# A graph layer's node sum and router, moved from wide TensorE products to POOL additions and narrow fp32 products

**Profiler page.** One profiled execution on the slowest core, in us unless ns is written; L12 is line 12 of the kernel. 1 busy time (PEld: TensorE's weight loads), 2 busy tenths in 40 slices (PEclk: granted clock), 3 DMA queues, 4 the chain that ended last, 5 costly groups with the idle time before them and its releaser, 6 DMA issues.

```text
span 2352.3 us, 48535 instructions
## 1 busy us (share of the span) xinstructions
PE 2185.0 (93%) x14496; PEld 1696.0 (72%) x14496; DVE 1702.4 (72%) x4296; ACT 1639.9 (70%) x3876; POOL 1744.0 (74%) x3196
## 2 busy tenths in 40 slices
PE   5779999999999999999999999999999999998864
PEld 3557777777777777777777777777777777776653
DVE  4576858677686867768685867768686876868468
ACT  3676767676776767677676767777676766767357
POOL 3778878787777878777787878777787877778124
PEclk8989999999999999999999999999999999999987
DMA  5896584756657484665657475665748466564877
GB/s 180 270 292 213 149 250 135 245 160 191 194 158 226 142 259 135 206 189 184 196 148 253 132 242 162 192 193 158 227 142 264 131 202 190 184 188 144 323 284 288
DMA packets 212900, 471.60 MB, mean 200 GB/s; under 512 B 40800, under 2 KB 48992, under 8 KB 205856
## 3 DMA queue, kind: packets, MB, share of 16 engines
q1 hardware_dynamic: 211872, 467.45, 64.6%
q10 hardware_dynamic: 768, 1.05, 0.2%
HBM read 269.11 MB, written 65.01 MB: 142 GB/s over the span
## 4 chain that ended last, share of the span: by engine, by line
PE 58%; DVE 13%; POOL 10%; issue 8%; ACT 3%; DMA 3%; SPq 3%; ACTq 0%; DVEq 0%; POOLq 0%
PE t_bank L396 12%; PE p_bank L294 10%; PE p_bank L296 10%; PE p_bank L295 10%; PE o_bank L417 7%; PE s_bank L374 6%; POOL fold L793 5%; POOL fold L795 3%; DVE att L598 3%; SPq L824 2%; POOL fold L800 2%; DMA x_kept<-x 2%; PE o_bank L340 1%; DVE x L755 1%; ACT att L491 1%
## 5 line engine op out<-in xcount | busy, mean ns | idle before, releaser
L793 POOL TENSOR_TENSOR fold<-att 128x256 f32<-128x256 f32 x1024 | 766.4, 748 | 327.7 <-DVE nmax L598 224.0
L598 DVE CUSTOM_DVE_ANT_0 att<-s_bank,adj_t 128x512 f32<-128x512 f32 x1024 | 693.1, 683 | 347.7 <-PE s_bank L374 346.7
L491 ACT ACTIVATE att<-att,nmax 128x512 f32<-128x512 f32 x1024 | 738.5, 722 | 169.3 <-POOL fold L793 160.0
L558 ACT ACTIVATE pt<-t_bank 128x512 f32<-128x512 f32 x832 | 491.9, 597 | 329.5 <-PE o_bank L417 231.5
L396 PEld LDWEIGHTS t_bank<-ident,att 128*128 128x128 f32 x4096 | 503.6, 142 | 191.6 <-issue 64.3
L396 PE MATMUL t_bank<-ident,att 128*128 128x128 f32 x4096 | 629.4, 277 | 12.1 <-ACT pt L558 7.8
L795 POOL TENSOR_TENSOR fold<-fold 128x128 f32<-128x128 f32 x1024 | 497.9, 486 | 80.3
L374 PE MATMUL s_bank<-k_stack,q_stack 128*128 128x512 f32 x1024 | 497.1, 486 | 56.1 <-DVE nmax L598 47.2
L800 POOL TENSOR_TENSOR fold<-fold 128x64 f32<-128x64 f32 x1024 | 356.2, 348 | 80.2
L374 PEld LDWEIGHTS s_bank<-k_stack,q_stack 128*128 128x128 f32 x1024 | 197.5, 193 | 77.7 <-DVE nmax L598 62.3
L417 PE MATMUL o_bank<-pt,v 128*32 128x256 f32 x4096 | 248.6, 383 | 3.6 <-issue 1.9
(11 more groups left out here) (371 smaller groups left out, 3656.4 us busy)
## 6 DMA issues: line engine op xcount, KB each, us to landing
q_stack<-qk_t SPq DMA_DIRECT2D x1024, 64.0 KB, 3.7
k_stack<-qk_t SPq DMA_DIRECT2D x1008, 64.0 KB, 2.0
qk_w<-qk_split SPq DMA_DIRECT2D x121, 512.0 KB, 5.3
slot_a<-expert_split SPq DMA_DIRECT2D x16, 2048.0 KB, 8.1
slot_b<-vo_split SPq DMA_DIRECT2D x15, 2048.0 KB, 8.2
slot_a<-vo_split SPq DMA_DIRECT2D x15, 2048.0 KB, 9.6
stage<-in_xT SPq DMA_DIRECT2D x16, 1024.0 KB, 5.6
adj_t<-in_adj SPq DMA_DIRECT2D x64, 256.0 KB, 8.3
```

What stands on the lines that cost most here:

```text
L491: eng.activation(att[:, u % 4, j, :], att[:, u % 4, j, :], ACT.Exp, bias=nmax[:, u % 4, j:j + 1], scale=-1.0, accum_out=rsum[:, u % 4, j:j ...
L558: eng.activation(pt[:, j, :, (u % 2) * P:(u % 2 + 1) * P], t_bank[r % 2][:, :].rearrange("p (m n) -> p m n", m=NT), ACT.Copy).then_inc(act ...
L598: eng.tensor_tensor_reduce(out=att[:, u % 4, j, :], in0=s_bank[r % 2][:, :], in1=adj_t[:, t, :], scale=-2.0, scalar=3.0e38, op0=ALU.add, o ...
L793: eng.tensor_tensor(fold1[:, :], a[:, 0:256], a[:, 256:512], ALU.add).then_inc(pool_fold1, 1)
```

**Starting point.**

| quantity | value |
|---|---|
| median of 3 runs | 2356.05 us (2354.02 to 2356.96) |
| the profiled execution | 2354.1 us, span 2352.3 us |
| PE busy | 2185.0 us (93%) |
| PEld (weight loads) | 1696.0 us (72%) |
| DVE busy | 1702.4 us (72%) |
| ACT busy | 1639.9 us (70%) |
| POOL busy | 1744.0 us (74%) |
| granted TensorE clock, mean | 0.974 |
| chain that ended last | PE 58%, DVE 13%, POOL 10%, issue 8%, ACT 3%, DMA 3%, SPq 3% |

**Computes.**

```python
scores = x.mean(axis=1) @ router_w + router_b      # x is x1; the mean is over the nodes
top1 = jnp.argmax(scores, axis=-1)
W = expert_w[top1]
support = jnp.einsum('bnh,bhk->bnk', x, W)
out = jnp.einsum('bnm,bmk->bnk', adj, support)
...                                                # batch norm per expert, ReLU
x = _layernorm(x + relu_out)
```

**Change tried.** The fp32 sum over nodes is made in two parts. POOL adds the four tiles of x1 in three additions of 128 x 512, at steps (7,1), (7,3) and (8,1), into a corner of a buffer that is free then; four narrow products then use the summed tile as the stationary operand and a column of ones as the moving one, so that the sum lands with features on the partitions. VectorE scales it to the mean, and four products with the router's weights, loaded once at the start, give the scores on every partition. VectorE's overwriting of x1 waits for the additions. The sum now stands behind the first S tile and the router behind the second; the router uses the other o_bank. The load of the router's weights for each graph is gone. In the tail, behind the last graph's attention, POOL adds nothing and the four tiles of x1 go through sixteen narrow products.

```diff
+NODES_AT = {(7, 1): 0, (7, 3): 1, (8, 1): 2}
...
-    ("Q+", 0), ("K+", 0), ("sum-", 0), ("S-", 0), ("route-", 0), ("S-", 1),
+    ("Q+", 0), ("K+", 0), ("S-", 0), ("sum-", 0), ("S-", 1), ("route-", 0),
...
-COST = {"sum-": 0.7, "route-": 0.1}
-HALF_SLOTS = [4, 4] * 2 + [3, 3] * 4 + [4, 2] + [2, 2] + [2, 1.5] + [3.3, 3.3] * 7
+COST = {"sum-": 0.16, "route-": 0.16}
+HALF_SLOTS = [4, 4] * 2 + [3, 3] * 4 + [4, 2] + [2, 2] + [2, 1.5] + [3.15, 3.15] * 7
+TAIL_AT = {"sum-": (8, 2), "route-": (9, 1)}
...
+        router = sb("router", [P, DT, E])
+        ones = small[:, 2:3]
+        nodes = [sup_f[0][:, 3, :], sup_f[1][:, 3, :]]
...
-                return o_bank[0]
+                return o_bank[task[0] == "route-"]
...
             elif name == "sum-":
-                wait(eng, dve_lo["X"], b, NT, c + 1 - NT)
-                for part in (x1t, x1_lo_home(b)):
-                    mm = eng.matmul(bank[:, :], ones_r[:, :].to_broadcast([P, P]), part[:, c, :],
-                                    start=(c == 0 and part is x1t), stop=(c == NT - 1 and part is not x1t))
+                if c == 0 and b < B:
+                    wait(eng, pool_nodes, b, 3, 0)
+                elif c == 0:
+                    wait(eng, dve_x1, b, NT, 0)
+                parts = nodes[:1] if b < B else [x1_home(b)[:, t, :] for t in range(NT)]
+                for k, part in enumerate(parts):
+                    mm = eng.matmul(bank[:, c:c + 1], part[:, c * P:(c + 1) * P], ones[:, :], start=(k == 0),
+                                    stop=(k == len(parts) - 1))
             elif name == "route-":
                 if c == 0:
                     wait(eng, dve_mean, b, 1, 0)
-                    mm = eng.matmul(bank[:, 0:E], score.to_broadcast([E, P]), ident[0:E, 0:E], start=True, stop=True)
-                    mm.then_inc(pe["route"], 1)
+                    eng.wait_ge(ld_rw, 16)
+                mm = eng.matmul(bank[:, 0:E], score[:, c:c + 1].to_broadcast([P, P]), router[:, c, :],
+                                start=(c == 0), stop=(c == DT - 1))
             elif name == "S-":
...
+                if i == 0:
+                    wait(eng, dve_lo["X"], b, NT, c + 1 - NT)
...
             elif name == "sum-":
                 wait(eng, pe["sum"], b, 1, 0)
-                wait(eng, ld_rw, b, 16, 0)
-                eng.tensor_tensor_reduce(out=bank[0:E, :], in0=bank[0:E, :], in1=stage[0:E, 0, :], scale=1.0 / N, scalar=0.0,
-                                         op0=ALU.mult, op1=ALU.add, accum_out=score).then_inc(dve_mean, 1)
+                eng.tensor_scalar(score, bank[:, 0:DT], 1.0 / N, None, ALU.mult).then_inc(dve_mean, 1)
...
                 if u == 8 and j in (0, 1) and has_prev:
+                    if b < B:
+                        wait(eng, pool_nodes, b, 3, j - 2)
...
+        def pool_node_sum(eng, b, n):
+
+            if n == 0:
+                wait(eng, pe["M"], b, DT, -DT)
+                if b == 1:
+                    wait_late_stores(eng)
+            if n < 2:
+                wait(eng, dve_x1, b, NT, 2 * n + 2 - NT)
+                eng.tensor_tensor(nodes[n], x1[:, 2 * n, :], x1[:, 2 * n + 1, :], ALU.add).then_inc(pool_nodes, 1)
+            else:
+                wait(eng, pool_nodes, b, 3, -1)
+                eng.tensor_tensor(nodes[0], nodes[0], nodes[1], ALU.add).then_inc(pool_nodes, 1)
...
+                if (u, j) in NODES_AT and has_prev and attends:
+                    pool_node_sum(eng, b, NODES_AT[u, j])
...
-                wait(eng, pool_at, b, NT, 0)
-                wait(eng, act_xt, b, DT, (1 + has_next) * DT)
-                wait(eng, dve_xt, b, DT, (1 + has_next) * DT)
-                eng.dma_start(stage[0:E, 0, :], router_w).then_inc(ld_rw, 16)
...
+            sp.dma_start(router[:, :, :], router_w.rearrange("(c p) e -> p c e", p=P)).then_inc(ld_rw, 16)
```

More of the change, by code:

```diff
@@ L127, in build_gnn_layers @@
         small = sb("small", [P, 64])
-        ones_r = sb("ones_r", [P, 1], F32R)
+        router = sb("router", [P, DT, E])
+        ones = small[:, 2:3]
+        nodes = [sup_f[0][:, 3, :], sup_f[1][:, 3, :]]
         eps_c = small[:, 1:2]
@@ L131, in build_gnn_layers @@
         ln_std, ln_rstd = small[:, 24:28], small[:, 28:32]
-        score = small[0:E, 20:21]
+        score = small[:, 20:24]
         ln_var, ln_half = small[:, 12:16], small[:, 16:20]
@@ L164, in build_gnn_layers @@
         pool_fold1 = sem("pool_fold1"); pool_halved = sem("pool_halved"); pool_fold2 = sem("pool_fold2"); pool_at = sem("pool_at")
-        pool_const = sem("pool_const")
+        pool_const = sem("pool_const"); pool_nodes = sem("pool_nodes")
         ld_const = sem("ld_const"); ld_raw = sem("ld_raw"); st_qk = [sem("st_q"), sem("st_k")]; st_v = sem("st_v")
@@ L287, in plan @@
         def plan(u, kind):
-            return [[c for c in step_chunks[HG * u + j] if present(c[0][0], *kind)] for j in range(HG)]
+            work = [[c for c in step_chunks[HG * u + j] if present(c[0][0], *kind)] for j in range(HG)]
+            if not kind[2]:
+                work = [[c for c in row if c[0][0] not in TAIL_AT] for row in work]
+                for name, (at, j) in TAIL_AT.items():
+                    if u == at:
+                        work[j] = [((name, 0), c) for c in range(4)] + work[j]
+            return work
         def three_pass(eng, bank, lhs, rhs, kt, last):
@@ L309, in pe_chunk @@
                 wait(eng, dve_scaled, b, PAIRS, 3 if kind[2] else 0)
-            elif c == 0 and name != "route-":
+            elif c == 0 and name == "route-":
+                wait(eng, dve_scaled, b, PAIRS, 4 if kind[2] else 0)
+            elif c == 0:
                 wait_bank(eng, b, task, kind, kind_before)
@@ L358, in pe_chunk @@
                                 lambda h: sup[:, h, c, :], c, c == DT - 1)
-            if c == 3 and name != "route-":
+            if c == 3:
                 mm.then_inc(pe[name.rstrip("+-")], 1)
@@ L398, in pe_turn, with pe_pv @@
             mm.then_inc(pe["turn"], 1)
-        def pe_pv(eng, b, pair, routed):
+        def pe_pv(eng, b, pair, has_prev):
             g, bank = (pair % PAIRS) // 2, o_bank[pair % 2]
-            if routed:
+            if pair == 4 and has_prev:
+                wait(eng, dve_mean, b, 1, 0)
+            if pair == 5 and has_prev:
                 wait(eng, dve_route, b, 4, 1 - 4)
@@ L452, in pe_slot @@
                 if closes:
-                    pe_pv(eng, b, u // 2 - 1, u == 10 and has_prev)
+                    pe_pv(eng, b, u // 2 - 1, has_prev)
         def act_task(eng, b, task, kind):
@@ L846, in sp_slot @@
                 wait(eng, dve_xt, b, DT, DT)
-                wait(eng, dve_mean, b, 1, -1)
                 eng.dma_start(stage[:, :, :], dram(adjT, b, -1).rearrange("(t p) n -> p t n", p=P))\
@@ L879, in sp_slot @@
                 stack(eng, b, 1, 3)
-            if u == 0 and not attends:
-                wait(eng, pool_at, b, NT, 0)
-                eng.dma_start(stage[0:E, 0, :], router_w).then_inc(ld_rw, 16)
             if u == 7 and has_prev and attends:
@@ L960, in sp_last @@
             if u == 10:
-                wait(eng, dve_mean, b, 1, 0)
                 wait(eng, pool_at, b, NT, 0)
@@ L989, in sp_tail @@
             if u == 11:
-                wait(eng, dve_mean, b, 1, 0)
+                wait(eng, pool_at, b, NT, 0)
                 fetch_x1(eng, 12)
@@ L1106, in _ @@
             pool.memset(ident[:, :], 0.0).then_inc(pool_const, 1)
-            pool.memset(ones_r[:, :].bitcast(F32), 1.0).then_inc(pool_const, 1)
+            pool.memset(ones[:, :], 1.0).then_inc(pool_const, 1)
             pool.memset(eps_c[:, :], EPS).then_inc(pool_const, 1)
@@ L1312 @@
         ("wvT", flip(inputs["L0_gnn_Wv"])), ("woT", flip(inputs["L0_gnn_Wo"])),
-        ("router_w", flip(inputs["L1_gnn_router_w"])),
+        ("router_w", np.ascontiguousarray(inputs["L1_gnn_router_w"])),
         ("router_b", np.ascontiguousarray(inputs["L1_gnn_router_b"]).reshape(1, -1)),
@@ L1317 @@
     ]
-    nc = bacc.Bacc("TRN2", target_bir_lowering=False, num_devices=1, dynamic_dma_scratch_size=1024)
+    nc = bacc.Bacc("TRN2", target_bir_lowering=False, num_devices=1, dynamic_dma_scratch_size=512)
     arrays, args = {}, []
```

**Outcome.** Run time went up by 1.0%.

The changed kernel takes 2381.11 us (median of 6 runs, 2376.39 to 2388.34) against 2357.27 us before (6 runs, 2354.02 to 2359.97): the ratio is 1.0102, with a 95% interval of 1.0085 to 1.0119. It is slower by 23.8 us.

A forecast was written before the change was run, and what follows sets the result against it. TensorE was taken to set the pace in the loop over graphs. A 15 us loss less 2.4 us saved there and 2 us in the tail gave about 10 us longer: 2366 us, between 2342 and 2380.

The forecast's parts named there:

- Direction and path: Kernel about 10 us longer (slower 0.50): POOL's additions delay VectorE's overwriting of x1, its logits come later, TensorE waits.
- Size of TensorE's loss: Loop over graphs: TensorE, waiting for VectorE's later logits, should lose about 1.0 us per graph, 15 us.
- 1.5 us for which VectorE would stand: Ahead of overwriting x1: two additions put POOL near 1072.7 us, where VectorE wants to overwrite at 1071.19 us.
- The wait that was named: VectorE's wait for POOL's additions ahead of overwriting x1, put at 1.5 us.
- TensorE's saving: Per graph: wide products (1.9 us) and old router product (0.6 us) replaced by 2.4 us; about 0.15 us saved, 2.4 in all.
- The tail: Behind the last graph: an earlier choice takes most of the 2.8 us wait for the expert away, say 2 us.
- periods of 137.0 us: Loop over graphs: fifteen nearly equal periods in the trace, with TensorE busy for 134.4 us of one.
- The other side: Narrow passes overlap at half spacing, POOL's lag is absorbed by its lead over ScalarE: 1.2 us per graph gained; faster 0.28.

**Why the kernel became slower, and where the prediction failed.**

The main cause: three additions of 128 x 512 on POOL, 1.29 us each, stand in a stretch of the graph (units 7 and 8) in which POOL always has a fold waiting and VectorE is crowded as well. In the kernel before, POOL waited for no logit from 1061.98 to 1085.68 us, and VectorE was busy for 18.25 of 19.73 us around these units (1061.22 to 1080.95 us), and for 11.04 of 16.60 us in units 12 and 13. VectorE's logits come 1.87 us later there, TensorE waits 2.32 us for one of them, and TensorE is the engine that sets the pace. With the additions cut to one column and the order, the products and the waits of the change left in, the kernel took 2346.65 us instead of 2381.11; with additions of the same length put five units later, where nobody waits for them, it took 2344.88 us; with the additions alone put into the kernel before, it took 2403.58 us instead of 2357.0.

Point by point:

- **Direction and path.** The prediction said that POOL's additions would hold VectorE up ahead of overwriting x1, that its logits would come later and that TensorE would lose the time. The direction came out, and so did the path: TensorE's wait for logits went from 47.2 to 74.5 us.
- **Size of TensorE's loss: the failed step.** The forecast was 2366 us, at most 2380 us, and 2381.11 us were measured. TensorE's lost time was put at 1.0 us per graph, out of 1.5 us for which VectorE would stand. Measured in a graph at full clock, TensorE's idle time rose by 2.2 us (2.73 to 4.93). Two things were left out. The 1.5 us counted only the queue ahead of the second addition, and the logits came 1.87 us later: VectorE already waits 0.78 us for the folds behind the first addition, and its overwriting of two tiles of x1 took 2.08 us instead of 1.64. And no part of that lag was absorbed: TensorE had waited only 0.10 us for these logits before, and by its own saving it now came 0.35 us earlier, only to wait.
- **The wait that was named is not the cause by itself.** With VectorE's wait for the additions taken away, and POOL adding as much over other data, a graph still took 135.64 us (135.54 with the wait, 134.26 before). The additions' length in that stretch costs the time, by whichever way it comes: folds that stand behind, VectorE's instructions stretched, or the sum's products waiting for the third addition. The runs don't separate these.
- **TensorE's saving was underrated.** It was put at 0.15 us per graph, with the narrow products at 1.2 us a set (the terms, 1.9 and 0.6 us less 2.4, give 0.1). A set took 0.81 us from its first pass to the next product (1085.95 to 1086.76 us), with no entry or exit to pay, and TensorE's busy time fell by 0.92 us per graph. The Trainium skill (TensorE: Matmul & The Clock Gate, section LDWEIGHTS) gives a weight load as the number of columns divided by 1.2, in ns, by estimate 107 ns for 128 columns. The trace agrees at full clock: 0.81 us for eight passes is 0.10 us each.
- **The tail went the other way: the second failed step.** It was to win 2 us by an earlier choice. There the sum is made of sixteen narrow products, 32 passes, which took 6.8 us (2242.33 to 2249.14 us), while the eight wide ones took 3.55 us (2223.14 to 2226.69 us). The granted clock was 0.50, the lower level of 1.2 GHz, in both, behind idle times of 5.0 and 6.6 us. Counted from the last score product, the router came 2.3 us later than before (53.7 and 51.4 us), the wait for the expert's weights fell only from 2.8 to 2.0 us, and the span behind that product grew from 173.2 to 175.2 us.
- **A figure was misread.** The prediction spoke of periods of 137.0 us. They are 134.2 to 135.3 us before (134.26 us in the graph shown). The sum did not use that figure, but the idle time of TensorE was less well known by it.
- **The other side.** The strongest way to a faster kernel was that narrow passes overlap at half the spacing and POOL's lag is absorbed, with 2336 us. The spacing did not halve, and the lag was not absorbed. A shorter time was there all the same, by 10 to 12 us, with the additions out of that stretch or cut short. Neither of those two kernels forms the sum of x1 over the nodes, so they show what the place costs and are no kernel to use.

The sum by the traces: 17.5 us over the fourteen graphs from the second to the fifteenth, 1.3 us ahead of them, and 3.8 us from the start of the last graph to the end, half of it behind the last score product: 22.7 us of span. The forecast had 15 less 2.4 us for the graphs and a gain of 2 us in the tail. In the fifteenth graph about 3.2 us were not lost in waiting but go with the clock: it was granted at 0.50 for 6.82 us, TensorE was busy 133.81 us there instead of 130.65 us in a graph at full clock, and no other profiled run had so long a stretch of it there. The other way, six of the fourteen graphs of the kernel before had a stretch at the lower level; they took 134.6 to 135.3 us, the others 134.2 to 134.3 us. The first graph, which has no additions, took 139.1 us at a granted clock of 0.88, and 136.5 us at 0.92 in the kernel with its additions over other data. Why the clock fell in these places the runs don't show. It is not the main cause: the graphs at full clock differ by 1.3 us too.

**What to carry to other kernels.**

Before work is given to an engine with idle time, look at the gaps of that engine in the very stretch where the work must stand, not at its share of the span: POOL had 26% of the span free, but in that stretch a fold was always waiting for it. Then look at who reads its results next and how much lead is left; here a lag of a few folds on POOL reached the engine that sets the pace through VectorE, for whose logits it had already waited 0.10 us, so that no lead was left. In this kernel the additions had to be done before x1 was overwritten, so they could not simply be put where POOL had gaps. Such a deadline belongs in the price.

**What the runs showed of the hardware.**

Narrow fp32 products with a stationary operand of 128 x 128 took two passes each. A pass took 0.10 us at the full clock, with one column streamed or four (0.81 us for eight passes in both), and 0.21 us at the lower level with one column (6.8 us for 32).

An instruction of VectorE with two inputs in SBUF took longer while POOL made the third addition: 1.50 us instead of 0.54 us for a subtraction of 128 x 256 where the additions ran over other data, and the addition took 1.47 instead of 1.29 us. Two subtractions of 128 x 512 took 2.08 us in the changed kernel beside folds alone, the addition being over, and 1.64 us before, with folds beside them too; what made that difference no run isolates. The Trainium skill (GPSIMD Engine Reference, section 1, Specifications) says that POOL shares its SBUF interfaces with VectorE and contends with VectorE's instructions that have two SBUF inputs. These rows agree with it, but no run here had the additions without that sharing, so how much of the 2.2 us it explains is not known.
